# State-space rows: injection and scan of two channel blocks per VectorE instruction

## The diff under test

An injection now covers two channel blocks, with `ps_b` read twice by a broadcast, and writes both banks of `ps_d`. A scan runs over the same two blocks as one line of 1024 elements. So that nothing is carried from the last time of one block into the first time of the next, the decay of time 0 is held at zero in both `dA` buffers: it is written once by a memset before the rows, and ScalarE writes only times 1 to 511. A step is now inject, scan, inject, scan, each after the one before; `v_db` comes with the second injection, `v_h` with the second scan.

```diff
--- before.py
+++ after.py
@@ -1369,7 +1369,7 @@
         alog = sb("v_alog", [P, NC, NS], stack=st)
         aexp = sb("v_aexp", [P, NC, NS], stack=st)
         A = sb("v_A", [P, NC, NS], stack=st)
-        ps_y, ps_w, ps_b, ps_d = psum[0:4], psum[4], psum[5], psum[6:8]
+        ps_y, ps_w, ps_b, ps_d = psum[0:4], psum[4], psum[5], g["banks"][:, 6:8, :]
 
         yk = [[a[:, k, :] for k in range(TOPK)] for a in (*h, *hC)]
         dg = [[dA[j % 2][:, j // 2, k * P:(k + 1) * P] for k in range(TOPK)] for j in range(NT)]
@@ -1577,7 +1577,7 @@
                         if m >= 2:
                             act.wait_ge(v_h, ZERO + m - 1)
                         for c in range(NC):
-                            ins = act.activation(dA[m % 2][:, c, :], delta[b % 2][:, c, :], ACT.Exp,
+                            ins = act.activation(dA[m % 2][:, c, 1:], delta[b % 2][:, c, 1:], ACT.Exp,
                                                  scale=A[:, c, n:n + 1])
                         ins.then_inc(v_da, 1)
                         if b + 1 < NB:
@@ -1641,12 +1641,18 @@
                     for c in range(NC):
                         dve.tensor_tensor(row_of(b, c), row_of(b, c), ps_y[c][:], ALU.add).then_inc(v_out, 1)
 
-                def scan(m, c):
-                    return dve.tensor_tensor_scan(h[m % 2][:, c, :], dA[m % 2][:, c, :], ps_d[c % 2][:], 0.0,
+                def flat(x):
+                    return x.rearrange("p c t -> p (c t)")
+
+                def scan(m, half):
+
+                    two = slice(2 * half, 2 * half + 2)
+                    return dve.tensor_tensor_scan(flat(h[m % 2][:, two, :]), flat(dA[m % 2][:, two, :]), flat(ps_d), 0.0,
                                                   ALU.mult, ALU.add)
 
-                def inject(m, c):
-                    return dve.tensor_tensor(ps_d[c % 2][:], du[:, c, :], ps_b[:], ALU.mult)
+                def inject(half):
+                    both = ps_b.rearrange("p (o t) -> p o t", o=1).to_broadcast([P, 2, T])
+                    return dve.tensor_tensor(ps_d, du[:, 2 * half:2 * half + 2, :], both, ALU.mult)
 
                 def row(b):
                     dve.wait_ge(v_u, ZERO + b * NC + NC)
@@ -1659,22 +1665,16 @@
                         dve.wait_ge(v_b, ZERO + m + 1)
                         if m:
                             dve.wait_ge(v_h, ZERO + m)
-                        own(inject(m, 0))
-                        own(inject(m, 1))
+                        own(inject(0))
                         dve.wait_ge(v_da, ZERO + m + 1)
                         if m >= 2:
                             dve.wait_ge(v_hc, ZERO + m - 1)
                         own.sync()
                         own(scan(m, 0))
                         own.sync()
-                        own(inject(m, 2))
-                        own(scan(m, 1))
-                        own.sync()
-                        inject(m, 3).then_inc(v_db, 1)
-                        own(scan(m, 2))
+                        inject(1).then_inc(v_db, 1)
                         dve.wait_ge(v_db, ZERO + m + 1)
-                        own.sync()
-                        scan(m, 3).then_inc(v_h, 1)
+                        scan(m, 1).then_inc(v_h, 1)
                         if n == 1 and b:
                             take(b - 1)
                         if b + 1 < NB and n == 13:
@@ -1702,6 +1702,8 @@
                 gated(NB - 2)
                 add(NB - 1)
                 delta_of(0)
+                for s in range(2):
+                    own(dve.memset(dA[s][:, :, 0:1], 0.0))
                 gated(NB - 1)
                 for b in range(NB):
                     row(b)
```

## What the kernel has to compute

```
delta   = softplus(dt @ dtproj_w.T + dtproj_b)
deltaA  = exp(delta[..., None] * A)                              # A = -exp(A_log)
deltaBu = delta[..., None] * Bm[:, :, None, :] * u_bld[..., None]
def step(h, inp):
    dA, dBu, c = inp
    h = dA * h + dBu
    y = einsum('bdn,bn->bd', h, c)
    return (h, y)
h0 = zeros((b, d, n))
y  = scan of step over time, plus u_bld * D_skip
```

## The kernel as it stood

| what | value |
|---|---|
| time, median of 3 runs | 2622.06 us (2619.06 to 2622.82) |
| profiled execution, its own time | 2631.74 us |
| its span, first to last instruction | 2630.2 us |
| mean granted TensorE clock | 0.926 of full speed |
| TensorE matmul busy (PE) | 2148.8 us, 82% |
| VectorE busy (DVE) | 1846.4 us, 70% |
| ScalarE busy (ACT) | 940.4 us, 36% |
| GpSimd busy (POOL) | 542.9 us, 21% |
| the 256 scans, L1645 | 311.3 us, 1216 ns each |
| the 256 injections, L1649 | 171.8 us, 694 ns each |
| the 64 multiplies by C on GpSimd, L1421 | 300.7 us, 4698 ns each |

### One profiled run, no edit

One profiled execution on the slowest core, in us unless ns is written; L12 is line 12 of the kernel. 1 busy time (PEld: TensorE's weight loads), 2 busy tenths in 40 slices (PEclk: granted clock), 3 DMA queues, 4 the chain that ended last, 5 costly groups with the idle time before them and its releaser, 6 DMA issues. The chain is left out here.

```text
span 2630.2 us, 27239 instructions
## 1 busy us (share of the span) xinstructions
PE 2148.8 (82%) x8342; PEld 1126.8 (43%) x8343; DVE 1846.4 (70%) x2463; ACT 940.4 (36%) x1751; POOL 542.9 (21%) x322
## 2 busy tenths in 40 slices
PE   0579999976999889899899997869787977498873
PEld 0245555542543355555455564733232322143331
DVE  8689999971141068788788612359999999548865
ACT  1366666652200034344344321144444443222320
POOL 0100000001016310100100002715656555300000
PEclk9989999988999999999899998979898988799986
DMA  2513031203004353632622213711110111301001
GB/s 92 188 49 129 25 129 65 81 17 131 0 0 180 120 205 117 215 129 96 244 96 96 88 64 132 219 32 36 29 36 29 36 29 36 109 16 32 16 0 32
DMA packets 115022, 221.93 MB, mean 84 GB/s; under 512 B 11761, under 2 KB 28657, under 8 KB 114929
## 3 DMA queue, kind: packets, MB, share of 16 engines
q1 hardware_dynamic: 95216, 152.58, 17.4%
q0 software_dynamic: 19712, 68.17, 7.5%
HBM read 140.89 MB, written 79.82 MB: 84 GB/s over the span
## 5 line engine op out<-in xcount | busy, mean ns | idle before, releaser
L1421 POOL TENSOR_TENSOR v_hC<-v_h,v_c 128x2048 f32<-128x2048 f32 x64 | 300.7, 4698 | 259.5 <-DVE v_h L1645 259.5
L1645 DVE TENSOR_TENSOR_SCAN v_h<-v_dA,bank 128x512 f32<-128x512 f32 x256 | 311.3, 1216 | 15.0
L1492 PE MATMUL bank<-v_hC,ident 128*128 128x512 f32 x512 | 263.1, 663 | 14.7 <-DVE X L1642 10.9
L1200 PE MATMUL bank<-wg,xgT 128*128 x640 | 213.7, 478 | 28.6 <-DMA wd<-in_WdT 28.6
L1221 PE MATMUL bank<-wd,hT 128*128 (+1 forms) x480 | 221.2, 596 | 9.3 <-DVE hT L1295 9.1
L1580 ACT ACTIVATE v_dA<-v_delta,v_A 128x512 f32<-128x512 f32 x256 | 163.2, 709 | 151.8 <-DVE v_h L1645 151.8
L1206 PE MATMUL bank<-wu,xgT 128*128 x640 | 203.0, 460 | 0.0
L1492 PEld LDWEIGHTS bank<-v_hC,ident 128*128 128x128 f32 x512 | 110.4, 217 | 164.1 <-issue 145.6
L1649 DVE TENSOR_TENSOR bank<-v_dut,bank 128x512 f32<-128x512 f32 x256 | 171.8, 694 | 10.5 <-PE bank L1477 0.5
L1200 PEld LDWEIGHTS bank<-wg,xgT 128*128 128x128 f32 x640 | 125.5, 197 | 123.6 <-issue 75.4
L1477 PE MATMUL bank<-v_bcT,ident 128*128 128x512 f32 x128 | 78.5, 698 | 101.6 <-DVE bank L1649 100.5
(11 more groups left out here) (300 smaller groups left out, 3768.7 us busy)
## 6 DMA issues: line engine op xcount, KB each, us to landing
Xe_scratch<-zeros SPq DMA_DIRECT2D x16, 1280.0 KB, 11.5
xg<-Xe_scratch SPq DMA_DIRECT2D x80, 256.0 KB, 2.8
Ye_scratch<-ys SPq DMA_DIRECT2D x80, 256.0 KB, 2.0
v_c<-C_scratch SPq DMA_DIRECT2D x64, 256.0 KB, 3.2
wg<-in_WgT POOLq DMA_DIRECT2D x16, 704.0 KB, 5.8
wu<-in_WuT POOLq DMA_DIRECT2D x16, 704.0 KB, 7.1
wkb_f<-in_f SPq DMA_DIRECT2D x32, 256.0 KB, 2.8
wd<-in_WdT POOLq DMA_DIRECT2D x16, 512.0 KB, 7.4
```

Source lines behind the costliest of these rows:

```text
L1200: mm = pe.matmul(ps_g[p][:, 0:I], xgT[p][:, c, :], wg[:, bass.ds(par * GW + c * I, I)], start=c == 0, stop=c == NC - 1)
L1421: pool.tensor_tensor(hC[m % 2][:], h[m % 2][:], ring[m % RING][:].rearrange("p (o t) -> p o t", o=1).to_broadcast([P, NC, T]), ALU.mult).t ...
L1492: mm = pe.matmul(ps_y[c][:], ident[:], hC[m % 2][:, c, :], start=n == 0, stop=n == NS - 1, skip_group_check=True)
L1645: return dve.tensor_tensor_scan(h[m % 2][:, c, :], dA[m % 2][:, c, :], ps_d[c % 2][:], 0.0, ALU.mult, ALU.add)
```

## Expected

The prediction took VectorE to set the pace over 64 state steps of 7.77 us. It summed 2622 - 23 (shorter steps) + 3 (TensorE's loss and the memsets) = 2602 us, range 2595 to 2614.

## Measured

The edit saved 0.83% of the run time.

The kernel takes 2602.09 us (median of 4 runs, 2595.91 to 2605.68) against 2622.44 before (4 runs): a ratio of 0.9917, 95% interval 0.9902 to 0.9931. That is 20 us less.

The account below looks back on a forecast made before the run.

Parts of the forecast that it names:

- What bounds the stage: State-space stage: VectorE sets the pace through 64 state steps of 7.77 us each, with almost nothing of a step idle.
- The size of a step: VectorE's step: only fixed cost of four instructions and some handovers goes; 7.41 us, saving 0.36 us, 64 times: 23 us.
- instruction terms: VectorE's wide instructions in a step: an injection of 1024 columns takes 1.23 us, a scan of 1024 takes 2.28.
- the handover from the second injection to the second scan: VectorE's gap between these two instructions in the new step, put at 0.12 us.
- What TensorE gives back: Steps convolving or projecting the next row: TensorE can't follow; six would gain 2.2 us, 0.9 lost, three rows: about 2.5.
- the slack: TensorE's spread for the next step ends at 1785.84, 1.3 us before it is needed at 1787.15.
- The sum: Whole kernel: 2622 - 23 + 3 = 2602 us.
- the two memsets: Outside the steps: they cost under 0.5 us.
- The way to the other side: Scan time all proportional to length, wide injection 0.1 us more: step 7.91 us, kernel 2631 us; slower had chance 0.03.

## Looking back

### Why the prediction was right, and where two of its terms were off

The forecast was 2602 us, faster with a chance of 0.91; the kernel takes 2602.09, against 2622.44 before. The number is closer than the reasoning, and that is luck: a gain that was reckoned some 5 us too small met a loss that was reckoned some 4 us too small.

**What bounds the stage: right.** The forecast took VectorE as the pace maker of 64 steps of 7.77 us, and every step of the kernel before is within some hundredths of it, but for those with an extra VectorE instruction and one of 8.13. The main cause of the 20 us is that VectorE's own chain in a step became 0.44 us shorter: 7.775 to 7.335 us in the steps where nothing else binds.

**The size of a step: mechanism half right.** The forecast said that only the fixed cost of four instructions and some handovers can go, and made the new step 7.41 us. Its instruction terms were near: a wide injection takes 1.229 us (1.23 forecast), a wide scan 2.286 (2.28). The first of the two terms that were off is the handover from the second injection to the second scan, 0.12 us in the sum and 0.03 in the trace. With the kernel before merely put in another order (two injections, two scans, two injections, two scans, all 512 wide, no wait inside a pair) a step is already 7.555 us and the kernel takes 2611.17 us against 2624.94. So half of the gain, 0.22 us a step, is not width at all. The old order had five places where an instruction waited for the end of the one before it and three where two could overlap; the pairs have four and four. The wait that went stood between the last two scans of a step: they take 2.54 us with it and 2.33 without. Widening the injections then gives 0.125 us (7.43), widening the scans 0.095 (7.335). "VectorE: DVE Perf Modes" of the Trainium skill, section "The TRN2 errata", gives an fp32 tensor_tensor as (N+151)/0.96 ns, an estimate of 1224 ns for 1024 columns; the trace agrees, with 1229, though the data here lie partly in PSUM.

**What TensorE gives back: right in kind, too small.** This is the second term. The forecast saw that TensorE is busy throughout while it convolves and projects the next row. It took six such steps in a run at 0.36 us, 2.2 us in each of three rows, and let 1.3 us of it be kept, because the spread of B ended 1.3 us before it was needed; so 0.9 us a row were lost, about 2.5 in all. Measured, a row loses 2.0 to 2.4 us: five steps take 7.6 to 8.2 us instead of 7.34. With two single steps near 7.7 the loss is 7.2 us.

The larger part of the miss is the size of the run. Seven steps are involved in each row, two that shorten and five that do not, and each would have gained 0.44 us, so 3.1 us were at stake and not 2.2. The smaller part is the slack: 0.7 to 1.0 us were kept of the 3.1, and not 1.3. The choice of that slack was a mistake too, for a shorter one is in the same trace: ScalarE evicts the convolution's bank ahead of the next decays, and those decays ended 0.47 us before their scan. Once the slack is gone a step is as long as TensorE's own work in it, 7.73 us.

Two runs separate the parts. With half of the convolution's matmuls left out, the five steps fall to 7.33 to 7.43 us and the stage is 4.6 us shorter: the load of TensorE is the cause. With ScalarE's evictions moved behind the next decays the waits for the decays fall from 8.5 to 1.4 us and the run of long steps begins one or two steps later, but 5.9 us of waits for the spread appear, the steps in the run stay at 7.73, two new ones of 7.89 come, and the kernel takes 2602.31 us: the second limit stood right behind the first.

**The sum.** From the first to the last of the 64 steps, 63 distances, 0.44 us each would be 27.7 us; 20.8 came. The difference of 6.9 is the 7.2 lost, less 0.35 from one step that was long before as well and is not now. The forecast had 23 less 3. Of these 3, up to 0.5 were for the two memsets, which take 0.07 us together.

**The way to the other side did not come.** The forecast named two things that would have made the kernel slower: a scan whose time is all proportional to its length, and an injection across two banks that takes 0.1 us more. A scan has a fixed part, 0.146 us (twice 1216 ns less 2286), and an injection across two banks takes 1.23 us where two of one bank each take 1.29.

Left open: why single steps (7.71 in row 0, 7.69 in row 3) are long where TensorE is not full. In the trace each is one gap of VectorE, put down to the wait for its own last instruction: 0.48 us between a scan and the next injection in the one, where other steps have 0.11, and 0.48 between an injection and its scan in the other, where others have 0.13. TensorE is not what it waits for there: the spread that the first of them needs had ended at 1849.39, 1.6 us before the injection. Such single steps stand in other places in other runs, and no run was made on them.

### What to carry to other kernels

Before widening instructions on the engine that sets the pace, count its waits on itself: here the same narrow instructions in pairs, with no wait inside a pair, gave half of the gain of a step and needed no held decay. Then look for the least slack of every chain that must keep up, also of those that only pass through a third engine's queue (an eviction ahead of the work that the pace maker waits for); the least one says when a shortened step stops paying. And where another engine is already busy for all of a stretch, add up its own work in a step: once the slack is used, no step of the stretch can be shorter than that, and every one of them counts, at the full gain of a step.

### What the runs showed of the hardware

- Two VectorE scans of 512 columns with no wait between them take 2.33 us; with a wait for the first one's end they take 2.54, and one of 1024 columns takes 2.29. For two injections with no wait it is 1.29, for a wide one 1.23. So the second of two begins about 0.10 us before the first one's recorded end. "Perfetto Trace Analysis" of the Trainium skill, section "Optimizing Scalar/DVE Operations", says that the write-acknowledgement half of an instruction's latency overlaps with the next one; the trace agrees in that scans overlap too, by these 0.10 us of a fixed part of 0.146, but it doesn't show which part of the instruction it is that overlaps.
- A VectorE wait for its own last instruction leaves a gap of 0.03 to 0.04 us after a scan or injection in most places, 0.11 between the last two scans of the kernel before, 0.10 to 0.11 where the step turns over, and 0.11 to 0.14 ahead of the first scan, where three waits stand in a row. The number of waits alone does not settle it: two in a row left 0.11 between those two scans, and 0.03 between injection and scan in the reordered kernel.
- An activation over 511 columns that begins at the second element takes 709 ns, as one over 512 did.
